# Row maxima ahead of the last gathers in attention, step sizes two places sooner in the scan

### Which function is being tuned?

```python
# attention, B=2, S=1024, H=32, HD=16
q, k = rotary(x @ wq), rotary(x @ wk);  v = x @ wv
scores = einsum('bqhd,bkhd->bhqk', q, k) / sqrt(HD)       # causal
out = einsum('bhqk,bkhd->bqhd', softmax(scores), v) @ wo

# selective scan, DIN=1024, N=16, length 1024
dt = softplus(dt_r @ dt_proj_w.T + dt_bias)               # the step sizes
h = exp(dt_t * A) * h + dt_t * B_t * x_t                  # each of 16 states
y = sum_n(h * C_t)
y = (y + D * xc) * silu(z)
```

### Which lines change?

In attention, SyncE's gathers of the group's last unit (Q, second token block) are issued after the walk of the first half, and so behind `send_max`, which stands at `T`; they stood at the last `h`, ahead of it. The very first group keeps the old order. In the scan, TensorE's step-size matmul stands at place KC + 1 = 5 of a turn, where it stood at place KC + 3 = 7.

```diff
-                def split_out(Gn, par):
+                def gather(Gn, par):
+                    def bring(u):
+                        w = units[u][0]
+                        for q in kept:
+                            sp.wait_ge(q, Gn * 32 + 16 * (u // 2 + 1))
+                        if from_on(Gn, 2):
+                            sp.wait_ge(a.scores, Gn * (2 * NSC) - 2 * NSC)
+                        for row, part in enumerate((Q_PARTS, K_PARTS)[w]):
+                            sp.dma_start((q6, k6)[w][row * HD:row * HD + HD, par * GH:par * GH + GH, :],
+                                         scratch[w, part].rearrange("h r t -> r h t")).then_inc(rep[par], 16)
+                    return bring
+
+                def split_out(Gn, par, last_too):
+                    bring = gather(Gn, par)
                     def send(u):
...
-                        if tb == 0:
-                            return
-                        for q in kept:
-                            sp.wait_ge(q, Gn * 32 + 16 * (u // 2 + 1))
-                        if from_on(Gn, 2):
-                            sp.wait_ge(a.scores, Gn * (2 * NSC) - 2 * NSC)
-                        for row, part in enumerate((Q_PARTS, K_PARTS)[w]):
-                            sp.dma_start((q6, k6)[w][row * HD:row * HD + HD, par * GH:par * GH + GH, :],
-                                         scratch[w, part].rearrange("h r t -> r h t")).then_inc(rep[par], 16)
+                        if tb == 1 and (last_too or u < NU - 1):
+                            bring(u)
                     return send
...
                     if follows and x == 0:
-                        steps["h"] = split_out(G + 1, 1 - r)
+                        steps["h"] = split_out(G + 1, 1 - r, False)
                     if follows or x == 0:
                         steps["T"] = lambda n: send_max(Q + 1, r if x == 0 else 1 - r, 1 - x)
                     walk(ORDERS[x], steps)
+                    if follows and x == 0:
+                        gather(G + 1, 1 - r)(NU - 1)
...
-                walk(PROJECT, {"h": split_out(0, 0)})
+                walk(PROJECT, {"h": split_out(0, 0, True)})
...
-                        if scans and not last and n == KC + 3:
+                        if scans and not last and n == KC + 1:
                             step_sizes(T + 1, 1 - par, False, px)
```

### What did one profiled run look like?

How to read it: one execution, slowest core, us unless ns; L and a number is a source line. 1 busy time by engine, 2 the same in 40 slices (tenths; PEclk the granted TensorE clock), 3 DMA queues, 4 the chain that set the end, 5 groups by cost and what they waited for, 6 DMA issues and landing times. The chain is left out here.

```text
span 2431.0 us, 29384 instructions
## 1 busy us (share of the span) xinstructions
PE 1984.4 (82%) x7500; PEld 835.7 (34%) x7500; DVE 1694.1 (70%) x2531; ACT 1167.9 (48%) x2435; POOL 988.8 (41%) x775
## 2 busy tenths in 40 slices
PE   5579798797988948957888888888888877776997
PEld 3234334343433314523333323333333322223553
DVE  5457565565755705766499989998999989992554
ACT  3045464544645542225666675555766654430111
POOL 1000000000000001121299888888888878980221
PEclk9689898898988978978899889999888988888999
DMA  4351441514415043212411031002200030004220
GB/s 147 62 83 37 65 90 31 84 33 71 86 21 84 6 104 103 63 31 74 187 33 29 24 145 41 26 24 83 108 26 26 21 141 9 9 9 173 74 74 26
DMA packets 75333, 155.65 MB, mean 64 GB/s; under 512 B 13166, under 2 KB 26222, under 8 KB 70463
## 3 DMA queue, kind: packets, MB, share of 16 engines
q1 hardware_dynamic: 75199, 154.07, 24.3%
HBM read 119.47 MB, written 34.08 MB: 63 GB/s over the span
## 5 line engine op out<-in xcount | busy, mean ns | idle before, releaser
L1372 POOL TENSOR_TENSOR hc<-hs,work 128x512 f32<-128x512 f32 x512 | 672.4, 1329 | 124.3 <-DVE hs L1472 114.2
L1150 PE MATMUL ps<-hc,identity 128*128 128x512 f32 x1024 | 586.3, 686 | 118.5 <-POOL hc L1372 115.1
L509 ACT ACTIVATE probs<-ps 128x512 f32<-128x512 f32 (+1 forms) x608 | 316.3, 578 | 347.3 <-PE ps L419 250.9
L1315 ACT ACTIVATE ps<-dts,na 128x512 f32<-128x512 f32 x512 | 345.9, 684 | 184.6 <-DVE hs L1472 182.9
L1150 PEld LDWEIGHTS ps<-hc,identity 128*128 128x128 f32 x1024 | 198.4, 212 | 484.1 <-POOL hc L1372 340.8
L1472 DVE TENSOR_TENSOR_SCAN hs<-ps,state,dbx 128x512 f32<-128x512 f32 x256 | 317.1, 1270 | 31.6 <-ACT ps L1315 26.7
L1472 DVE TENSOR_TENSOR_SCAN hs<-ps,dbx 128x512 f32<-128x512 f32 x256 | 305.0, 1212 | 34.7 <-ACT state L1271 17.9
L625 POOL TENSOR_TENSOR t_sin<-q_swap,cos_sin 128x512 f32<-128x512 f32 x32 | 41.6, 1301 | 705.5 <-DVE q_swap L546 705.5
L583 DVE TENSOR_REDUCE mx<-ps 128x1 f32<-128x512 f32 (+3 forms) x432 | 271.3, 666 | 32.8 <-PE ps L383 17.3
L583 DVE TENSOR_REDUCE nm<-ps 128x1 f32<-128x384 f32 (+3 forms) x176 | 105.9, 640 | 268.2 <-PE ps L386 266.9
L416 PE MATMUL ps<-q,k 99*128 99x512 bf16 (+3 forms) x768 | 216.6, 336 | 91.7 <-DMA q<-m_parts 82.3
(11 more groups left out here) (178 smaller groups left out, 2414.6 us busy)
## 6 DMA issues: line engine op xcount, KB each, us to landing
work<-bc_d SPq DMA_DIRECT2D x32, 1024.0 KB, 10.8
split_parts<-parts SPq DMA_DIRECT2D x32, 384.0 KB, 4.7
k<-split_parts SPq DMA_DIRECT2D x48, 256.0 KB, 8.4
q<-split_parts SPq DMA_DIRECT2D x48, 256.0 KB, 8.9
wxr<-in_w_in SPq DMA_DIRECT2D x32, 256.0 KB, 2.7
wzr<-in_w_in SPq DMA_DIRECT2D x32, 256.0 KB, 2.7
y_d<-yo SPq DMA_DIRECT2D x32, 256.0 KB, 2.1
t_y<-y_d SPq DMA_DIRECT2D x4, 2048.0 KB, 10.1
```

Of the source, the lines that this page charges most:

```text
L509: act.activation(probs[:, j % 2, h:h + heads, hi - w:hi], st_ps[u % SLOTS][:, 0:heads * w].rearrange("p (x n) -> p x n", x=heads), ACT.Exp ...
L1150: pe.matmul(ps[:, PY, :], keep.ident[:], hc[:, n % HC_RING, :], start=False, stop=(n == NS - 1)).then_inc(s.ys, 1)
L1315: act.activation(ps[:, PDA + DA_SLOT[n], :], dts[:, par, :], ACT.Exp, scale=col(na, m, n)).then_inc(s.da, 1)
L1372: pool.tensor_tensor(hc[:, n % HC_RING, :], hs[:, n % RING, :], bcb[:, NS + n, :], ALU.mult).then_inc(s.hc, 1)
```

### How fast was the old version?

| | before |
|---|---|
| median of three runs | 2433.41 us (2431.41 to 2434.56) |
| profiled execution | 2432.82 us, span 2431.0 us |
| TensorE busy | 1984.4 us (82%) |
| VectorE busy | 1694.1 us (70%) |
| ScalarE busy | 1167.9 us (48%) |
| GpSimd busy | 988.8 us (41%) |

### What happened to the run time?

Faster: a run takes 2.9% less time than it did.

The changed kernel took 2363.07 us (median of four runs, 2362.2 to 2365.04) where the kernel before took 2433.59 us (four runs, 2431.41 to 2434.56), a ratio of 0.9713 with a 95% interval of 0.9696 to 0.9729: 70.5 us less.

The account below looks back on a forecast made before the run. The prediction took TensorE's wait for the row maxima as the limit in attention and VectorE as the busiest engine in the scan: 2433.4 - 35 - 23 = 2375 us, range 2358 to 2398.

Parts of the forecast that it names:

- two terms: Savings counted: 35 us in attention from TensorE's wait for row maxima, 23 us in the scan from VectorE's wait for the decay.
- the sum: Scan: of VectorE's waits for the decay, 35.1 us in 34 times, 23 us was counted as saved.
- the mechanism: Attention: row maxima land only behind the six gathers of Q; sent first, they land before TensorE's idleness begins.
- The risk that was named: Attention: gathers sharing queues with the output land 10 us later, delaying row maxima 2 us a group: 2447 us; slower 0.02.
- reading the win off that unit: Attention: first row-maximum unit starts near 373.4 instead of 378.67, 5.3 us per group, about 37 us for seven, counted 35.

### Why was the prediction right in its total and wrong in its two terms?

**Total.** 2375 us was forecast, and faster; 2363.07 us was measured, in the range of 2358 to 2398 and 12 us below the forecast. Attention was forecast at 35 us and gave 25 to 28; the scan was forecast at 23 us and gave 39 to 43. The two errors partly cancelled, so that the total came this close is in part luck.

**Main cause of the gain: ScalarE stood still in its own order in the scan.** The softplus of the next turn's step sizes stood in ScalarE's order ahead of the decays that VectorE scans next, and it waited for a TensorE matmul that came late: 5.14 us in the turn looked at, 158.2 us in 32 waits over the scan. With the matmul sooner these waits are 2.57 us and 91.2 us. The changed kernel issues that matmul 2.6 us sooner: it started 1.94 us behind the start of one of VectorE's scans (1527.41 against 1525.47) and now starts 0.63 us ahead of the same one (1483.06 against 1483.69). The forecast said 2.7 us, and that held. With the earlier matmul alone the kernel took 2384.54 us against 2427.34 us, and the scan 962.5 us against 1001.6 us. With TensorE left as it was, and only the softplus put behind two more decays on ScalarE, it took 2385.09 us. The same gain without touching TensorE shows that the late decays cost the time, and not anything in TensorE's own order. The Trainium skill, Perfetto Trace Analysis, in its section on the tensor engine instruction, says that ScalarE, VectorE and GpSimd work through their queues strictly in order; the trace agrees, with 5.14 us of idleness in front of decays that needed nothing from that matmul.

**The step that failed in the scan: the sum.** The forecast took the first wait only, VectorE's wait for the decay, 35.1 us over the stage, and counted 23 us of it, since some might be given back through buffers shared with GpSimd. That wait fell by 17.3 us, less than was counted, and nothing was given back. But VectorE's waits for ScalarE's copies of the state fell by 12.3 us (17.9 to 5.6) and those for GpSimd's products by 8.1 us to nothing. State copies stand behind the decays in ScalarE's order, so what makes decays late makes them late too. Both waits also went with only the softplus moved (5.8 and 0.2 us left), and both stayed with the attention part alone (18.8 and 7.0 us), so they belonged to the same stop. How exactly GpSimd's products came late from it was not traced.

**Attention: the mechanism was right.** The forecast had the row maxima, which the second half's scores need, waiting behind six larger transfers, the gathers of the next group's Q. They did: issued behind the six gathers they landed 11.3 us after issue (median of the group looked at), ahead of them 2.5 us. The kernel before shows it by itself, too: in the two groups' halves around 310 and 409 us, where no gathers are issued ahead of them, its maxima landed in 1.8 us. The Trainium skill, DMA: Bandwidth & Descriptors, section Queues, rings and completion order, says that a DMA engine consumes descriptors in ring order; these figures agree. The waits for the maxima vanished, and a shorter one for the gathers, 7.41 us in the same group where it had been 10.23, came in their place at the first row-maximum unit, the first matmuls that read the gathered Q. That unit came 22.63 us behind the split of the maxima before (378.67 - 356.04) and 16.89 us after (363.43 - 346.54): 5.7 us won, where 5.3 us were forecast. The risk that was named, gathers landing 10 us later, did not come true: they took 8.3 us from issue to landing where they had taken 8.6 (medians of that group).

**The step that failed in attention: reading the win off that unit.** The work between the old wait and the row-maximum unit took 7.9 us, the first 5.7 us of it at a granted clock of 0.50 (up to 376.50 us), behind 10 us of idleness. The same work took 5.0 us (350.97 to 356.01) at 1.00 in the changed kernel. TensorE then stopped for 7.4 us and did the next 6.1 us at 0.51. The half clock had not gone, it had moved behind the unit from which the win was read. At the next value unit, the one right behind the row-maximum units, 24.96 us behind the split before (381.00 - 356.04) and 21.26 us after (367.80 - 346.54), 3.7 us were left, and 26.4 us / 7 = 3.8 us is what attention gained per group. With six matmuls added in each of these waits the clock stayed at 1.00 in that group and the kernel took 2343.56 us instead of 2363.07; of these 19.5 us, 13.3 are left when each is set against the kernel before as measured beside it.

### What carries over to other kernels?

When an in-order engine waits for a late input, everything behind it in its order is late: add up all waits on that engine's later outputs, not only the first. If a small, urgent transfer is issued behind large ones, issue it first; then look for the next unit that needs the large ones, since the wait moves there. If TensorE stood idle before that stretch, count the work at the clock it will have, and ask where the slow stretch goes; filling the wait with matmuls into a bank that is overwritten was worth half to three quarters of what the reordering gave here.

### What did the runs show that was not expected?

Added work made the kernel faster: six matmuls of 128x512, which the trace shows as twelve (5.31 us busy), in a wait of 7.4 us, seven times, saved 13.3 to 19.5 us in all, where the reordering of attention itself gave 25 to 28. In the group looked at the row-maximum units took 2.0 us less (2.35 where it was 4.37), which for seven groups is 14 us; between the traces attention is 11.5 to 16.9 us shorter. Another 4.1 us lie between the last row maxima and the scan's first broadcast (340.1 us after the change, from 822.91 to 1163.02, and 336.0 us with the added matmuls, from 805.98 to 1141.95), where nothing was changed. Most of it is a stretch of the scan's preparation in which the same 196 matmuls ran at a higher granted clock, first in the full change, then with the added matmuls:

```profile
1055.80:1163.02 107.22, 78.12 (x196) 34.82 (x196) 59.11 (x124) 60.66 (x135) 15.19 (x12) 0.83 0.25 79
```

```profile
1037.99:1141.95 103.96, 74.83 (x196) 33.71 (x196) 59.14 (x124) 60.65 (x135) 15.19 (x12) 0.88 0.25 81
```

In the kernel before and with the attention part alone that stretch is 107.0 and 107.2 us, at 0.83 both. Why the clock differs there, some 300 us behind the last added matmul, is open.

Two quite different edits of the scan, a matmul two places sooner on TensorE and a softplus two places later on ScalarE, gave the same time within 0.6 us (2384.54 and 2385.09). Both together were not tried.
